# A transformer block with ternary-weight FFN: one pass over x instead of two at the start, and the row quantisation of a tile issued behind the next tile's copy

### What is the reference?

```python
# x: (8, 4096, 1024) f32; Wq, Wk, Wv: (1024, 128); Wo: (128, 1024)
# w_gate, w_up: (4096, 1024); w_down: (1024, 4096)
def weight_quant(w):                       # ternary, one scale per matrix
    scale = 1.0 / clip(mean(abs(w)), 1e-5)
    return clip(round(w * scale), -1, 1) / scale
def act_quant(x):                          # 8 bits, one scale per row
    scale = 127.0 / clip(max(abs(x), axis=-1, keepdims=True), 1e-5)
    return clip(round(x * scale), -128, 127) / scale
def bitlinear(x, w):
    return einsum('bsi,oi->bso', act_quant(x), weight_quant(w))

ln = layernorm(x)
Q, K, V = ln @ Wq, ln @ Wk, ln @ Wv
x = x + softmax(causal(Q @ K.T * 128 ** -0.5)) @ V @ Wo
ln = layernorm(x)
x = x + bitlinear(silu(bitlinear(ln, w_gate)) * bitlinear(ln, w_up), w_down)
```

### What does the change do?

In the first stage, each tile of x is now loaded once, and its statistics are computed tile by tile, in single columns, by VectorE, ScalarE and GpSimd, two tiles ahead of its LayerNorm. The weight pieces for the mean are 128x1024 in size for all three matrices (96 pieces rather than 64), go through three stages, and three of them are emitted per tile. LayerNorm writes one buffer rather than two in turn. In the gate/up stage, the rounding of tile i-1's product (with the maximum, the reciprocal and the scale before it) is emitted behind tile i's copy of the transposed input rather than at the end of tile i-1. The core of the diff:

```diff
@@ stages of the first pass @@
+    x3 = [x2_st[:, 0:D], x2_st[:, D:2 * D], wst2[:, 0:D]]
...
+    def emit_xload_p1(i):
+        par = i % 3
         w = []
-        if k >= 2:
...
+            w += [('S', s_lastx[i - 3]), ('V', v_s1[i - 3])]
...
-            for hh in range(2):
-                wpieces.append((wi, wd_ap[c * 128:(c + 1) * 128, hh * 2048:(hh + 1) * 2048], 2048))
+            for hh in range(4):
+                wpieces.append((wi, wd_ap[c * 128:(c + 1) * 128, hh * 1024:(hh + 1) * 1024], 1024))
...
-    w1stages = [wst2, kres.bitcast(F32)[:, 0:2048]]
-    wdstages = [nqh_sb.bitcast(F32)[:, 512:1536], nqt_sb.bitcast(F32)[:, 512:1536]]
+    w1stages = [wst2[:, 1024:2048],
+                nqh_sb.bitcast(F32)[:, 512:1536], nqt_sb.bitcast(F32)[:, 512:1536]]
...
+        par = idx % 3
+        dstap = w1stages[par][:, 0:wid]
+        w = [s_abs[idx - 3]] if idx >= 3 else []
...
+    def emit_p1_A(i):
+        par = i % 3
+        xs = x3[par]
+        c = p1c[par]
+        vw = [dg_x[i]]
+        if i >= 3:
+            vw.append(('G', g_m[i - 3]))
+        v_s1[i] = sc.op('v', (lambda xs=xs, c=c: (lambda e: e.reduce_sum(c['s1'], xs, axis=AX)))(),
+                        waits=vw, inc='V')
+        sw = [dg_x[i]]
+        if i >= 1:
+            sw.append(('S', s_sqa[i - 1]))
+        if i >= 3:
+            sw.append(('G', g_var[i - 3]))
+        s_sqa[i] = sc.op('s', (lambda xs=xs, c=c: (lambda e: e.activation(
+            ln_scr, xs, AF.Square, accum_out=c['sq'])))(), waits=sw, inc='S')
+
+    def emit_p1_B1(i):
+        c = p1c[i % 3]
+        gw = [('V', v_s1[i])]
+        if i >= 3:
+            gw.append(('V', v_m2[i - 3]))
+        g_m[i] = sc.op('g', (lambda c=c: (lambda e: e.tensor_scalar(
+            c['m'], c['s1'], INV_D, None, ALU.mult)))(), waits=gw, inc='G')
+        vw = [('G', g_m[i])]
+        if i >= 3:
+            vw.append(('G', g_var[i - 3]))
+        v_m2[i] = sc.op('v', (lambda c=c: (lambda e: e.tensor_scalar(
+            c['m2'], c['s1'], INV_D, c['m'], ALU.mult, ALU.mult)))(), waits=vw, inc='V')
+        gw = [('V', v_m2[i]), ('S', s_sqa[i])]
+        if i >= 3:
+            gw.append(('S', s_sd[i - 3]))
+        g_var[i] = sc.op('g', (lambda c=c: (lambda e: e.tensor_scalar(
+            c['var'], c['sq'], INV_D, c['m2'], ALU.mult, ALU.subtract)))(), waits=gw, inc='G')
+
+    def emit_p1_B2(i):
+        par = i % 3
+        xs = x3[par]
+        c = p1c[par]
+        sw = [('G', g_var[i])]
+        if i >= 3:
+            sw.append(('V', v_rstd[i - 3]))
+        s_sd[i] = sc.op('s', (lambda c=c: (lambda e: e.activation(
+            c['sd'], c['var'], AF.Sqrt, bias=eps_c)))(), waits=sw, inc='S')
+        vw = [('S', s_sd[i])]
+        if i >= 3:
+            vw += [('G', g_bm[i - 3]), ('S', s_lastx[i - 3])]
+        v_rstd[i] = sc.op('v', (lambda c=c: (lambda e: e.reciprocal(c['rstd'], c['sd'])))(),
+                          waits=vw, inc='V')
+        gw = [('V', v_rstd[i])]
+        if i >= 3:
+            gw.append(('S', s_lastx[i - 3]))
+        g_bm[i] = sc.op('g', (lambda c=c: (lambda e: e.tensor_scalar(
+            c['bm'], c['m'], -1.0, c['rstd'], ALU.mult, ALU.mult)))(), waits=gw, inc='G')
+        s_ln1 = sc.op('s', (lambda xs=xs, c=c: (lambda e: e.activation(
+            ln1_sb, xs, AF.Identity, scale=c['rstd'], bias=c['bm'])))(),
+            waits=[('G', g_bm[i])], inc='S')
+        s_lastx[i] = s_ln1
+        if i + 3 < NT:
+            emit_xload_p1(i + 3)
+        return s_ln1
...
+    emit_xload_p1(0)
+    emit_xload_p1(1)
+    emit_xload_p1(2)
+    emit_p1_A(0)
+    emit_p1_A(1)
+    emit_p1_B1(0)
     w1_next = 0
-    emit_xload_p0pair(0)
-    emit_xload_p0pair(1)
     for i in range(NT):
...
-    for i in range(NT):
-        par3 = i % 3
-        lb = i % 2
...
+        s_ln1x = emit_p1_B2(i)
+        if i + 1 < NT:
+            emit_p1_B1(i + 1)
+        if i + 2 < NT:
+            emit_p1_A(i + 2)
+        emit_p1_geo(i, s_ln1x)
+        for _ in range(3):
+            if w1_next < len(wpieces):
+                emit_w1_piece(w1_next)
...
+    def emit_ychain(i):
+        sc.op('v', lambda e: e.drain())
+        sc.op('v', lambda e: e.tensor_max(mh4[:, 0:2], mh4[:, 0:2], mh4[:, 2:4]), inc='V')
+        sc.op('v', lambda e: e.drain())
+        sc.op('v', lambda e: e.tensor_max(mh_c, mh4[:, 0:1], mh4[:, 1:2]), inc='V')
+        sc.op('v', lambda e: e.drain())
+        sc.op('v', lambda e: e.tensor_scalar(mhc_c, mh_c, EPS, None, ALU.max), inc='V')
+        sc.op('v', lambda e: e.drain())
+        sc.op('v', lambda e: e.reciprocal(rh_c, mhc_c), inc='V')
+        sc.op('v', lambda e: e.drain())
+        sc.op('v', lambda e: e.tensor_scalar(s2q_c, rh_c, 127.0, None, ALU.mult), inc='V')
+        sc.op('v', (lambda i=i: (lambda e: e.tensor_mul(c2_all[:, i:i + 1], mhc_c, wddq_c)))(), inc='V')
+        sc.op('v', lambda e: e.drain())
+        vv = sc.op('v', (lambda i=i: (lambda e: e.tensor_scalar(
+            h_sb, h_sb, s2q_c, cb_c, ALU.mult, ALU.add)))(),
+            waits=[('V', v_stt_q[(i, 3)])], inc='V')
+        s_nqh_t[i] = sc.op('s', lambda e: e.activation(nqh_sb, h_sb, AF.Identity, bias=ng_c),
+                           waits=[('V', vv)], inc='S')
+
...
         v_xqt = sc.op('v', (lambda par=par, aps=aps: (lambda e: e.tensor_copy(
             xqTb[par], aps.bitcast(BF16)[:, 0:1024])))(), waits=vw, inc='V')
+        if i >= 1:
+            emit_ychain(i - 1)
...
-        sc.op('v', lambda e: e.drain())
-        vv = sc.op('v', lambda e: e.tensor_max(mh4[:, 0:2], mh4[:, 0:2], mh4[:, 2:4]), inc='V')
-        sc.op('v', lambda e: e.drain())
-        vv = sc.op('v', lambda e: e.tensor_max(mh_c, mh4[:, 0:1], mh4[:, 1:2]), inc='V')
-        sc.op('v', lambda e: e.drain())
...
-        vv = sc.op('v', lambda e: e.tensor_scalar(h_sb, h_sb, s2q_c, cb_c, ALU.mult, ALU.add),
-                   waits=[('V', v_stt_q[(i, 3)])], inc='V')
-        s_nqh_t[i] = sc.op('s', lambda e: e.activation(nqh_sb, h_sb, AF.Identity, bias=ng_c),
-                           waits=[('V', vv)], inc='S')
+    emit_ychain(NT - 1)
```

More of the change, by code:

```diff
@@ L84, in _build @@
     x_st = [x2_st[:, 0:D], x2_st[:, D:2 * D]]
+    x3 = None
     ln_scr = sb("ln_scr", [128, D], F32)
-    x3 = [x2_st[:, 0:D], x2_st[:, D:2 * D], ln_scr]
-    xpair = [x2_st, qres.bitcast(F32)[:, 0:2048]]
     nqh_sb = sb("nqh_sb", [128, INNER], BF16)
@@ L98, in _build @@
     wsc = sb("wscales", [128, 8], F32)
-    p0s1 = sb("p0s1", [128, NT], F32)
-    p0sq = sb("p0sq", [128, NT], F32)
     tot_sb = sb("tot_sb", [1, 4], F32)
@@ L163, in _build @@
     dg_attnw = ('DGA', sc.cnt['DGA'])
+    dg_x = [None] * NT
     s_lastx = [0] * NT
[L166 to L173, removed]
-        w = []
-        if k >= 2:
[L176 to L188, removed]
-        if i >= 3:
[L190 to L194, removed]
+    def emit_xload_p1(i):
+        par = i % 3
+        w = []
+        if i >= 3:
+            w += [('S', s_lastx[i - 3]), ('V', v_s1[i - 3])]
         v = sc.op('g', (lambda i=i, par=par: (lambda e: e.dma_start(
-            out=x3[par], in_=x_d[i * 128:(i + 1) * 128, :])))(), waits=w, inc='DPX%d' % par, n=16)
-        dg_x1p[i] = ('DPX%d' % par, v)
+            out=x3[par], in_=x_d[i * 128:(i + 1) * 128, :])))(), waits=w, inc='DGX%d' % par, n=16)
+        dg_x[i] = ('DGX%d' % par, v)
     wpieces = []
@@ L216, in emit_w1_piece @@
         wi, src, wid = wpieces[idx]
[L217 to L227, removed]
+        par = idx % 3
+        dstap = w1stages[par][:, 0:wid]
+        w = [s_abs[idx - 3]] if idx >= 3 else []
         v = sc.op('q', (lambda src=src, dstap=dstap: (lambda e: e.dma_start(out=dstap, in_=src)))(),
-                  waits=w, inc=semn, n=16)
-        dq_p1w[idx] = (semn, v)
+                  waits=w, inc='DQW%d' % par, n=16)
+        dq_p1w[idx] = ('DQW%d' % par, v)
         col = wsums[:, idx:idx + 1]
@@ L246, in _build @@
     v_evQ = [0, 0]; s_evK = [0, 0]; v_evV = [0, 0]
-    ln1b = [nqh_sb[:, 0:1024], nqh_sb[:, 3072:4096]]
-    def emit_p1_geo(i, s_ln1, lb):
+    p1c = [dict(s1=st[:, 8 * k + 0:8 * k + 1], sq=st[:, 8 * k + 1:8 * k + 2],
+                m=st[:, 8 * k + 2:8 * k + 3], m2=st[:, 8 * k + 3:8 * k + 4],
+                var=st[:, 8 * k + 4:8 * k + 5], sd=st[:, 8 * k + 5:8 * k + 6],
+                rstd=st[:, 8 * k + 6:8 * k + 7], bm=st[:, 8 * k + 7:8 * k + 8])
+           for k in range(3)]
+    s_sqa = [0] * NT
@@ new lines, in _build @@
+    v_s1 = [0] * NT
+    g_m = [0] * NT
+    v_m2 = [0] * NT
+    g_var = [0] * NT
+    s_sd = [0] * NT
+    v_rstd = [0] * NT
+    g_bm = [0] * NT
+    def emit_p1_A(i):
[14 more added lines that the diff above has]
+            ln_scr, xs, AF.Square, accum_out=c['sq'])))(), waits=sw, inc='S')
@@ L251, in emit_p1_geo @@
+    def emit_p1_geo(i, s_ln1):
         par = i % 2
@@ L253, in emit_p1_geo @@
         tt = 0
-        src_ln1 = ln1b[lb]
         for c in range(HC):
-            tt = sc.op('t', (lambda c=c, par=par, src_ln1=src_ln1: (lambda e: e.transpose(
```

(25 more changed lines are left out.)

### Where does the old version spend its time?

One profiled execution on the slowest core, in us unless ns is written; L12 is line 12 of the kernel. 1 busy time (PEld: TensorE's weight loads), 2 busy tenths in 40 slices (PEclk: granted clock), 3 DMA queues, 4 the chain that ended last, 5 costly groups with the idle time before them and its releaser, 6 DMA issues.

```text
span 2734.2 us, 25106 instructions; the slowest of 8 cores (2715.7 to 2734.2 us)
## 1 busy us (share of the span) xinstructions
PE 1707.1 (62%) x9618; PEld 883.3 (32%) x9618; DVE 936.4 (34%) x1358; ACT 802.3 (29%) x734; POOL 67.3 (2%) x138
## 2 busy tenths in 40 slices
PE   0005552212312277777777778778778776999999
PEld 0004442212210133333333333333333333444444
DVE  2442225521137543343343343343343330111111
ACT  2432225644432233333333333333333321000000
POOL 1100000000001000000000000000000000000000
PEclk9999999755655599999999999999999997999999
DMA  7974446643347501011011011011011016444443
GB/s 222 317 267 153 153 133 233 240 140 106 95 146 263 185 31 38 32 47 39 31 47 41 29 47 43 27 47 45 25 47 47 16 51 226 154 154 152 151 149 118
DMA packets 74598, 306.83 MB, mean 112 GB/s; under 512 B 10864, under 2 KB 12912, under 8 KB 58096
## 3 DMA queue, kind: packets, MB, share of 16 engines
q1 hardware_dynamic: 37808, 177.29, 20.0%
q10 hardware_dynamic: 19584, 76.55, 6.9%
q0 software_dynamic: 17088, 51.39, 6.1%
HBM read 229.70 MB, written 76.55 MB: 112 GB/s over the span
## 4 chain that ended last, share of the span: by engine, by line
PE 58%; DMA 13%; DVE 12%; ACT 8%; issue 6%; DVEq 2%; POOL 1%; ACTq 0%; SPq 0%; POOLq 0%
PE pb L785 18%; PE pb L792 17%; PE pb L931 16%; DMA wdqh<-wdq_st 5%; DVE h_sb L804 3%; ACT kres L802 3%; DMA kres<-wut 2%; DMA kres<-wgt 2%; DMA x_st<-x 1%; DVE st_cols L809 1%; ACT nqh_sb L324 1%; ACT wdq_st L412 1%; DVE wsums L237 1%; PE pb L496 1%; PE pb L256 1%
## 5 line engine op out<-in xcount | busy, mean ns | idle before, releaser
L785 PE MATMUL pb<-wgq,qres 128*128 128x512 bf16 x2048 | 807.2, 394 | 287.8 <-DVE qres L768 253.2
L792 PE MATMUL pb<-wuq,qres 128*128 128x512 bf16 x2048 | 805.7, 393 | 0.0
L931 PE MATMUL pb<-wdq_sb,nqt_in 128*128 128x512 bf16 x2048 | 444.5, 380 | 19.0 <-DMA nqt_in<-nqh 19.0
L804 DVE SCALAR_TENSOR_TENSOR h_sb<-pb,st_cols,kres 128x1024 f32<-128x1024 f32 x128 | 164.3, 1284 | 735.7 <-ACT kres L802 735.7
L785 PEld LDWEIGHTS pb<-wgq,qres 128*128 128x128 bf16 x2048 | 206.9, 101 | 552.0 <-issue 332.9
L802 ACT ACTIVATE kres<-pb,st_cols 128x1024 f32<-128x1024 f32 x128 | 142.7, 1115 | 494.8 <-PE pb L792 333.2
L792 PEld LDWEIGHTS pb<-wuq,qres 128*128 128x128 bf16 x2048 | 205.6, 100 | 252.9 <-issue 33.2
L931 PEld LDWEIGHTS pb<-wdq_sb,nqt_in 128*128 128x128 bf16 x2048 | 200.9, 98 | 262.3 <-issue 22.2
L496 PE MATMUL pb<-qres,kres 128*128 128x128 bf16 x528 | 53.0, 262 | 235.8 <-ACT pt L514 221.4
L256 PE MATMUL pb<-ident_sb,nqh_sb 128*128 128x128 bf16 x256 | 32.4, 306 | 263.8 <-ACT nqh_sb L324 263.8
L862 ACT ACTIVATE nqh_sb<-h_sb,konst 128x4096 bf16<-128x4096 f32 x32 | 118.6, 3707 | 215.9 <-DVE h_sb L860 215.9
(11 more groups left out here) (158 smaller groups left out, 1403.4 us busy)
## 6 DMA issues: line engine op xcount, KB each, us to landing
nqh<-nqt_sb ACTq DMA_DIRECT2D x32, 1024.0 KB, 3.9
nqt_in<-nqh SPq DMA_DIRECT2D x32, 1024.0 KB, 5.1
x_st<-x POOLq DMA_DIRECT2D x54, 512.0 KB, 5.5
x_st<-x1h SPq DMA_DIRECT2D x32, 512.0 KB, 3.5
x_in<-x1h SPq DMA_DIRECT2D x32, 512.0 KB, 6.7
y<-out_sb ACTq DMA_DIRECT2D x32, 512.0 KB, 6.9
wstage<-wgt SPq DMA_DIRECT2D x12, 1024.0 KB, 7.3
wstage<-wut SPq DMA_DIRECT2D x12, 1024.0 KB, 7.0
```

The source lines that it names most:

```text
L785: tt = sc.op('t', (lambda c=c, o0=o0, gb=gb, half=half, par=par: (lambda e: e.matmul(gb[:, half * 512:(half + 1) * 512], xqTb[par][:, c * ...
L792: tt = sc.op('t', (lambda c=c, o0=o0, ub=ub, half=half, par=par: (lambda e: e.matmul(ub[:, half * 512:(half + 1) * 512], xqTb[par][:, c * ...
L804: v_stt_q[(i, qtr)] = sc.op('v', (lambda qtr=qtr, ub=ub, i=i: (lambda e: e.scalar_tensor_tensor(h_sb[:, qtr * 1024:(qtr + 1) * 1024], ub, ...
L931: tt = sc.op('t', (lambda c=c, half=half, par=par: (lambda e: e.matmul(dps[par][:, half * 512:(half + 1) * 512], nqt_in[par][:, c * 128:(c ...
```

### How long did it take before?

| | us |
|---|---|
| time, median of 3 (lowest to highest) | 2736.47 (2732.68 to 2738.98) |
| the profiled execution, its own time | 2735.99 |
| its span, slowest core (all cores) | 2734.2 (2715.7 to 2734.2) |
| PE busy | 1707.1 (62%) |
| DVE busy | 936.4 (34%) |
| ACT busy | 802.3 (29%) |
| HBM read, written | 229.70 MB, 76.55 MB |

### What did the forecast say?

TensorE was taken to set the gate/up pace, standing still about 8 us between token tiles; the first stage was to become a serial chain per tile. 2736 - 115 - 20 - 35 = 2566 us, range 2515 to 2625.

### Faster or slower?

Faster: a run takes 5.1% less time than it did.

The changed kernel takes 2595.29 us (median of 8 runs, 2593.52 to 2597.74), against 2735.48 us for the kernel before, measured beside it (2730.6 to 2741.37): a ratio of 0.9487, 95% interval 0.9477 to 0.9498, 140 us less. That lies in the predicted range of 2515 to 2625, 29 us above the predicted 2566.

What follows compares the result with a forecast made beforehand.

Steps and rivals of the forecast that it cites:

- The copy: Gate/up tile boundaries: with the rounding chain issued behind the copy, it starts 3.7 us earlier at 31 boundaries, 115 us less.
- The ScalarE part of the rounding: Gate/up stage: the chain, run beside the matmuls, still ends its ScalarE part before the first SiLU.
- The clock: First gate/up matmuls after the gap: half-rate cost about 1.5 us per tile; a 4.4 us gap may avoid it, 20 us less.
- The first stage: Two passes over x become one: 10.5 to 11 us per tile, 32 tiles, 30 us start-up, near 380, 35 us less.
- The way in which the kernel could have ended slower: First stage: loads not overlapping the chain, 7.6 us in series with about 8.5 per tile; kernel near 2750 us, slower 0.03.

### Why was the prediction right, and which term was mis-sized?

**The main cause.** Most of the 140 us comes from the gate/up stage, where TensorE no longer waits at each tile boundary for the rounding of the tile before. The copy of the transposed input, which TensorE needs for its next matmul, had stood behind that rounding on VectorE; with the rounding issued behind the copy, the gap fell from 8.1 to 4.2 us and the stage by 103 us (from tile 0 to tile 31: 1264.5 to 1161.1). With this part alone the kernel took 2628.66 us, 105 us less than the kernel before; with the one pass over x alone it took 2700.81 us, 33 us less. The forecast was 170 us less in all.

**The copy: right, a little low.** The prediction took the distance from the end of the reduction that really precedes the copy to the copy's start, 3.7 us, times 31 boundaries, 115 us, all on the path, with the rounding running beside the matmuls. The gap shrank by 3.9 us, since copy and reduction now even overlap slightly (the copy starts at 1055.14, the reduction ends at 1055.23). TensorE's waits for the copy fell from 253.2 us to 131.2 us (129.7 before gate matmuls and 1.5 before one up matmul) on the slowest cores, 122 us; some 4 us of this, the last of the 31 boundaries, lies behind the stage's last transposes and so not in the 103 us. The ScalarE part of the rounding ended before the first SiLU, as forecast (1063.90 against 1064.82).

**The clock: the step that failed.** The prediction saw that the first matmuls behind the 8 us gap ran at about half clock (nine in 3.36 us; that is 1.4 us over nine at 0.22 us, which it put at 1.5). It said that a gap of some 4.4 us "may or may not cost that", and took 20 us off. The gap of 4.2 us costs it at every tile, and rather more: 9.7 slow matmuls (over 0.55 us instead of 0.38) per tile on core 0 rather than 7.5. Each is about 0.21 us slower in its spacing (0.43 against 0.22 us), so 2.2 x 0.21 x 31 is some 14 us lost in place of 20 gained. The measured tile fell from 40.8 to 37.4 us, 3.3 us of the 3.9 that the gap shrank. That term swung by 34 us; with the waits, which fell by 7 us more than forecast, it leaves 27 of the 29 us by which the prediction was too low. The range, 59 us wide on that side, held the error.

That the standstill is the reason was shown: with 18 useless matmuls in the gap, TensorE reached its first gate matmul no earlier, yet its granted clock was 1.00 in the mean of the stage (0.93 without them), the tile took 35.40 us, and the kernel 2528.28 us, 67 us less than the changed one. The Trainium skill (TensorE: Matmul & The Clock Gate, section "HAM oscillation — how this bites in real kernels") describes the same picture for a wait that recurs between bursts: the clock is throttled again on every pass of the loop. The traces here agree, with granted clocks of 0.50 and 0.53, about 1.2 of 2.4 GHz, behind the gap in neighbouring tiles.

**The first stage: right.** The prediction put the chain of a tile at 10.5 to 11 us, 32 times, with a start-up of 30 us, and the gain at 35 us. On core 0 the first LayerNorm starts at 29.7 us, a tile takes 10.97 us, the stage ends at 375.2 us instead of 410.2 in the mean of the cores, 35.0 us earlier, and the kernel reads 16.8 MB less (229.70 to 212.93 MB), as forecast. The sweep over x that went had taken 194 us, but each of the 32 tiles became some 4 us dearer (10.97 us against 6.9 us before, where the transposes of 32 tiles ran from 195.8 to 409.7 on core 5), as the statistics and two more weight pieces moved into its chain. The way in which the kernel could have ended slower, loads in series with the chain, did not come about: with the absolute sums taken over half of the weights and all bytes still loaded, the tile fell to 10.12 us and the stage ended at 345.0 us.

**Not foreseen, and small.** Attention and projection, what follows the last gate/up transposes, and the down stage differ by 4 us in all, the last tile boundary among them.

### What carries over to other kernels?

On an engine that runs in order, put the short step that the bottleneck engine waits for ahead of longer work that nobody needs yet; read from the trace what stands between the last real input of that step and its start, and take that distance times the number of tiles as the gain. When a gap of the bottleneck engine shrinks but does not close, do not count on its clock coming back: price the matmuls behind it at the low rate, as the traces before show them, and if the gap must stay, try keeping TensorE busy in it. Merging two passes saves the bytes of one, and pays with what joins the chain of each tile.

### What did the runs show of the hardware that was not expected?

A shorter standstill left more slow matmuls behind it than a longer one: 9.7 per tile after 4.2 us, 7.5 after 8.1 us. The windows show how that can be. Before, on core 5, the low clock began within the gap at each of the tiles 1 to 30, so part of it passed while nothing ran:

```profile
1103.45:1111.54 8.09, 0.00 (x0) 0.03 (x1) 6.37 (x10) 1.40 (x2) 0.00 (x0) 0.78 0.00 0
```

After, on core 0, it began within the shorter gap in 17 of 30 tiles, and more of it fell on matmuls (a granted clock of 0.79 in the gap, then 0.50 for 4.64 us of matmuls). In the other 13 it began only once the matmuls had started again at full rate (1.00 for 1.08 us, then 0.53 for 3.63 us), and those tiles have no more slow matmuls than before. What makes it fall at one moment rather than the other was not tried.

Work that nothing reads made the kernel faster: 18 matmuls per tile, 3.9 us of TensorE time each tile, gave 67 us over the changed kernel, 61 of them in the gate/up stage.
